# Decoder layer: the cross attention's values computed in the self attention, all rotation sums on GpSimd

## The diff under test

The values of the cross attention leave the steps. In the self attention, 16 units (`context_values`) project them for pairs of key head groups, with the context's columns as the stationary side, so that no transposes are needed; ScalarE copies each unit out of PSUM to a stage buffer and it goes to device memory (`v_store`). In the steps a load brings one half's values back, ScalarE rounds them and GpSimd makes the remainder. The context is loaded and split at n = 0 of the self attention, its second half in the upper half of the buffers of the normalized tokens, and later moved by a DMA. All five sums of the rotations (`combine`) are on GpSimd, where VectorE did two. The projections rotate over three PSUM banks, both transposes of probabilities use one, and the four output projections stand together at the end of a step; the softmax on VectorE goes by score half. The diff, cut to its core:

```diff
+        units_early = {1: 0, 2: 2, 5: 6, 7: 9, 11: 14}
+        units_late = {1: 1, 2: 3, 3: 4, 4: 5, 5: 7, 6: 8, 7: 10, 8: 11, 9: 12, 10: 13, 11: 15}
+        pair_splits = {3: 1, 6: 2, 9: 3}
...
+        def bank2(n):
+            return (PJ[0], PJ[1], TR[1], PJ[0], PJ[1])[n]
...
+        def load_pair(sp, f):
+            for i in range(2):
+                sp.dma_start(vg_raw[f % 2][:, i, :, :], wv_in[1 + 2 * f + i]).then_inc(vg_ld[f % 2], 16)
+        def load_values(sp, w, hf):
+            sp.dma_start(v_raw[hf][:, :, :], v_store[w][hf]).then_inc(v_ld[hf], 16)
...
+            for u in range(4 * GP):
+                f, v = divmod(u, 4)
+                hf, t = v // 2, v % 2 * 2
+                sp.wait_ge(vg_out, u + 1)
+                for i in range(2):
+                    sp.dma_start(v_store[2 * f + i][hf][:, t:t + 2, :], stage[u % 2][:, :, i, :]).then_inc(vg_kept[u % 2], 16)
+                if v == 3 and f + 2 < GP:
+                    load_pair(sp, f + 2)
+            load_kq(sp, 1)
...
-            with sp.Fori(2, G + 1) as w:
-                sp.wait_ge(w_lo, 6 * w)
-                load_qkv(sp, w)
-                sp.wait_ge(wo_lo, 4 * w)
-                load_wo(sp, w)
-            sp.wait_ge(w_lo, 6 * (G + 1))
+            with sp.Fori(1, G) as w:
+                sp.wait_ge(w_lo, 5 * w + 6)
+                load_kq(sp, w + 1)
+                sp.wait_ge(v_lo, 2 * w - 1)
+                load_values(sp, w, 0)
+                sp.wait_ge(wo_lo, 4 * w + 4)
+                load_wo(sp, w + 1)
+                sp.wait_ge(v_lo, 2 * w)
+                load_values(sp, w, 1)
...
+            def context_values(u):
+                f, v = divmod(u, 4)
+                hf = v // 2
+                if v == 0:
+                    pe.wait_ge(vg_lo, f + 1)
+                if u in (0, 2):
+                    pe.wait_ge(ctx_lo, NK * (hf + 1))
+                if u:
+                    pe.wait_ge(vg_out, u)
+                w = [vg_hi[:, :, :, :], vg_low[:, f % 2, :, :, :]]
+                for t in range(2):
+                    for k in range(NK):
+                        m = passes(PJ[1][:, t * QT:(t + 1) * QT], [h[:, k, tok(v % 2 * 2 + t)] for h in ctx[hf]],
+                                   [h[:, :, k, :] for h in w], k == 0, k == NK - 1)
+                m.then_inc(vg_mm, 1)
             def project2(i, hf, n):
-                m = NROPE * i
-                if n == 2:
-                    pe.wait_ge(a2.vT, count(i + 1))
-                elif above_zero(m + n - 2 if n > 2 else m):
-                    pe.wait_ge(a2.bank_free, count(m + n - 2 if n > 2 else m - 1 + n))
-                src = xT if n > 1 else cT[hf]
-                cols = half(hf) if n > 1 else slice(None)
+                read = NROPE * i + (-1, 0, 0, 1, 2)[n]
+                if above_zero(read):
+                    pe.wait_ge(a2.bank_free, count(read))
+                src = xT if n else cT[hf]
+                cols = half(hf) if n else slice(None)
                 for k in range(NK):
-                    t = passes(PJ[n % 2][:, :], [h[n][:, k, :] for h in w_pieces], [h[:, k, cols] for h in src],
+                    t = passes(bank2(n)[:, :], [h[n + 1][:, k, :] for h in w_pieces], [h[:, k, cols] for h in src],
                                k == 0, k == NK - 1)
                 t.then_inc(a2.proj, 1)
...
-            def turn_values2(i):
-                pe.wait_ge(a2.vT, count(i + 1))
-                if above_zero(TR2 * i - 1):
-                    pe.wait_ge(a2.tr_lo, count(TR2 * i - 1))
-                for t in range(4):
-                    m = nc.tensor.transpose(TR[0][:, tok(t)], vT2[:, tok(t)], ident)
-                m.then_inc(a2.tr, 1)
...
-            def step2(i, hf, first=False):
+            def step2(i, hf, w, first=False):
                 def projection(n):
                     if hf == 0:
-                        pe.wait_ge(w_lo, count(3 * i + 7 + n))
+                        pe.wait_ge(w_lo, count(5 * w + 7 + n))
                     project2(i, hf, n)
-                def projected(t):
-                    project_out2(i - 1, t)
-                for n in range(4):
-                    projection(n)
-                    if first and n == 0:
-                        pe.wait_ge(ln_lo, 2 * NT - 2)
-                        norm_transpose(2 * NT - 2)
+                projection(0)
+                if first:
+                    pe.wait_ge(ln_lo, 2 * NT - 2)
+                    norm_transpose(2 * NT - 2)
+                projection(1)
                 if not first:
                     turn_probs2(i - 1, 0)
+                projection(2)
+                if not first:
                     turn_probs2(i - 1, 1)
-                projection(4)
+                projection(3)
                 if not first:
                     attend2(i - 1, 0)
                     attend2(i - 1, 1)
-                projection(5)
-                if not first:
+                projection(4)
+                if first:
+                    project_out1(NT - 1)
+                else:
+                    attend2(i - 1, 2)
+                    attend2(i - 1, 3)
                     if hf == 1:
                         pe.wait_ge(wo_lo, count(2 * i + 6))
-                    projected(0)
-                    attend2(i - 1, 2)
-                    attend2(i - 1, 3)
-                    projected(1)
-                    projected(2)
-                if first:
-                    project_out1(NT - 1)
-                    pe.wait_ge(ln_lo, 2 * NT - 1)
-                turn_values2(i)
-                if not first:
-                    projected(3)
+                    for t in range(NO):
+                        project_out2(i - 1, t)
                 scores2(i, first)
...
+            def context_hi(c):
+                act.wait_ge(ctx_ld[c], 16)
+                for k in range(NK):
+                    rounded(ctx[c][0][:, k, :], ctx_raw[c][:, k, :]).then_inc(ctx_hi, 1)
+            def pair_hi(f):
+                act.wait_ge(vg_ld[f % 2], 32 * (f // 2 + 1))
+                if f:
+                    act.wait_ge(vg_mm, 4 * f)
+                rounded(vg_hi[:, :, :, :], vg_raw[f % 2]).then_inc(vg_split, 1)
+            def keep_context_values(u):
+                act.wait_ge(vg_mm, u + 1)
+                if u >= 2:
+                    act.wait_ge(vg_kept[u % 2], 32 * (u // 2))
+                nc.scalar.activation(stage[u % 2][:, :, :, :], PJ[1][:, :].rearrange("p (t i d) -> p t i d", t=2, i=2),
+                                     ACT.Copy).then_inc(vg_out, 1)
...
-                if n < 3:
-                    act.wait_ge(a.rope, count(3 * i + n + 1))
-                else:
-                    act.wait_ge(rope_late, count(2 * i + n - 2))
+                act.wait_ge(a.rope, count(NROPE * i + n + 1))
...
-            def keep_values2(i):
-                act.wait_ge(a2.proj, count(NPROJ * i + 1))
-                nc.scalar.activation(vT2, PJ[0][:, :], ACT.Copy).then_inc(a2.vT, 1)
-            def values_hi2(i):
-                act.wait_ge(a2.tr, count(TR2 * i + 1))
-                rounded(v2[0][:, :, :], TR[0][:, :].rearrange("p (b d) -> p b d", b=4)).then_inc(a2.tr_hi, 1)
+            def values_hi2(i, hf):
+                act.wait_ge(v_ld[hf], count(8 * i + 16 - 8 * hf))
+                if above_zero(NOU * i):
+                    act.wait_ge(a2.ou, count(NOU * i))
+                rounded(v2[0][:, :, :], v_raw[hf][:, :, :]).then_inc(v_hi, 1)
...
+            def pair_lo(f):
+                pool.wait_ge(vg_split, f + 1)
+                rest_of(vg_low[:, f % 2, :, :, :], vg_raw[f % 2], f32(vg_hi[:, :, :, :])).then_inc(vg_lo, 1)
...
+                if n == B:
+                    pool.wait_ge(a1.score, 2 * B)
+                    pool.wait_ge(vg_mm, 4 * GP)
+                    for h in range(2):
+                        nc.gpsimd.dma_start(c1T[h][:, :, :], ctx[1][h][:, :, :]).then_inc(ctx_kept, 16)
+                if n == 0:
                     context_lo(0)
-            context_lo(1)
+                    pair_lo(0)
+                    context_lo(1)
...
+            def values_lo2(i, hf):
+                pool.wait_ge(v_hi, count(i + 1))
+                rest_of(v2[1][:, :, :], v_raw[hf][:, :, :], f32(v2[0][:, :, :])).then_inc(v_lo, 1)
+            def step2(i, hf, w, first=False, last=False):
                 def next_piece(n):
                     if hf == 1 and not last:
-                        piece_rest(n, 3 * i + 9)
+                        piece_rest(n + 1, 5 * w + 10)
                 if not first:
                     normalize2(i - 1)
                 combine(i, hf, 0)
                 remainder(i, hf, 0)
                 combine(i, hf, 1)
+                lowest(i, hf, 0)
                 next_piece(0)
-                lowest(i, hf, 0)
                 remainder(i, hf, 1)
                 combine(i, hf, 2)
+                lowest(i, hf, 1)
                 next_piece(1)
-                for n in range(2, NROPE):
```

(144 more changed lines are left out.)

97 lines of the change are left out of this document (42 added, 55 removed).

## What the kernel has to compute

```python
def norm(x):  # over the last axis, eps 1e-5
    ...
# x: (16, 64, 512); context: (16, 64, 512); Wq, Wk, Wv, Wo of each attention
# self attention: 32 heads, 8 key heads, head 16, rotary, causal
x = x + self_attention(norm(x), Wq, Wk, Wv, Wo)

# cross attention: 32 query heads, 8 key heads, head 128
q = (norm(x) @ Wq).reshape(nb, q_len, 32, 128).transpose(0, 2, 1, 3)
k = (context @ Wk).reshape(nb, q_len, 8, 128).transpose(0, 2, 1, 3)
v = (context @ Wv).reshape(nb, q_len, 8, 128).transpose(0, 2, 1, 3)
q = q * cos + rotate_half(q) * sin
k = k * cos + rotate_half(k) * sin
k, v = repeat(k, 4, axis=1), repeat(v, 4, axis=1)
scores = where(mask == 0, -1e9, q @ k.T / sqrt(128))
x = x + (softmax(scores) @ v).transpose(0, 2, 1, 3).reshape(nb, q_len, 4096) @ Wo

# feed forward: row-wise int8 quantization, one product with int8 weights
x = x + quantized(norm(x)) @ qweight * iscale * wscale + bias
```

## The kernel as it stood

| what | value |
|---|---|
| median of 3 runs | 811.45 us (811.28 to 811.62) |
| the profiled execution: own time, span | 811.49 us, 809.7 us |
| TensorE (PE) busy | 725.3 us, 90% |
| VectorE (DVE) busy | 582.4 us, 72% |
| GpSimd (POOL) busy | 536.0 us, 66% |
| ScalarE (ACT) busy | 363.2 us, 45% |
| chain that ended last, by engine | PE 55%, DVE 20%, POOL 11%, issue 8%, ACT 4% |
| mean granted TensorE clock | 0.962 of full |

### One profiled run, no edit

The page is one execution under the profiler, slowest core; times in us unless marked ns, Lnnn a source line. Parts: engine busy times, 40 slices in busy tenths (PEclk is TensorE's granted clock), DMA queues, the critical chain, the costliest instruction groups (busy, mean ns, idle before and its releaser), DMA issues.

```text
span 809.7 us, 14039 instructions
## 1 busy us (share of the span) xinstructions
PE 725.3 (90%) x5024; PEld 586.5 (72%) x5024; DVE 582.4 (72%) x920; ACT 363.2 (45%) x934; POOL 536.0 (66%) x491
## 2 busy tenths in 40 slices
PE   5768998679599999999999999999999999999584
PEld 4658896567477777878777787877778778777451
DVE  5685668875486867668686766868676686868887
ACT  4587787663243434344343534433353443334332
POOL 3675767876586659558675955867595586756246
PEclk9898999989799999999999999999999999999796
DMA  8000000013042010201101020120102010000002
GB/s 319 2 1 2 1 2 14 26 66 117 6 138 71 10 53 0 78 0 52 66 12 52 0 78 0 52 68 10 52 0 78 0 52 13 0 26 1 1 24 81
DMA packets 9518, 32.80 MB, mean 41 GB/s; under 512 B 1296, under 2 KB 1424, under 8 KB 7056
## 3 DMA queue, kind: packets, MB, share of 16 engines
q1 hardware_dynamic: 9104, 31.37, 11.1%
q0 software_dynamic: 384, 1.05, 0.5%
HBM read 30.32 MB, written 2.10 MB: 40 GB/s over the span
## 4 chain that ended last, share of the span: by engine, by line
PE 55%; DVE 20%; POOL 11%; issue 8%; ACT 4%; DMA 2%; SPq 0%; POOLq 0%; DVEq 0%; ACTq 0%
PE bank L356 14%; PE bank L358 13%; PE bank L357 13%; PE bank L549 6%; POOL rot_sb L1093 3%; DVE o2l_sb L1324 2%; PE both L578 2%; DVE xn_sb L1216 2%; POOL xn_sb L965 2%; POOL q2l_sb L965 2%; DVE rot_sb L1314 1%; PE bank L471 1%; POOL rest_sb L965 1%; PE both L356 1%; PE both L358 1%
## 5 line engine op out<-in xcount | busy, mean ns | idle before, releaser
L356 PE MATMUL bank<-xTh_sb,wqh_sb 128*128 128x512 f32 (+1 forms) x320 | 123.0, 384 | 0.9 <-DVE xn_sb L1307 0.6
L357 PE MATMUL bank<-xTl_sb,wqh_sb 128*128 128x512 f32 (+1 forms) x320 | 119.6, 374 | 0.0
L358 PE MATMUL bank<-xTh_sb,wql_sb 128*128 128x512 f32 (+1 forms) x320 | 119.5, 374 | 0.0
L356 PE MATMUL bank<-woh_sb,o2h_sb 128*128 128x512 f32 x256 | 106.5, 416 | 13.7 <-DVE o2l_sb L1324 13.7
L357 PE MATMUL bank<-wol_sb,o2h_sb 128*128 128x512 f32 x256 | 101.9, 398 | 0.0
L358 PE MATMUL bank<-woh_sb,o2l_sb 128*128 128x512 f32 x256 | 101.8, 398 | 0.0
L1302 DVE TENSOR_TENSOR rot_sb<-bank,cos_sb 128x512 f32<-128x512 f32 x80 | 55.3, 692 | 54.5 <-PE bank L358 23.0
L1330 DVE TENSOR_TENSOR x_sb<-x_sb,bank 128x512 f32<-128x512 f32 x64 | 43.9, 687 | 57.4 <-PE bank L358 56.9
L1116 POOL TENSOR_TENSOR s_sb<-s_sb,rs_sb 128x512 f32<-128x512 f32 x30 | 30.7, 1044 | 73.7 <-DVE rs_sb L1433 73.7
L356 PEld LDWEIGHTS bank<-woh_sb,o2h_sb 128*128 128x128 f32 x256 | 48.6, 190 | 32.3 <-issue 16.6
L356 PEld LDWEIGHTS bank<-xTh_sb,wqh_sb 128*128 128x128 f32 x320 | 60.6, 189 | 14.7 <-issue 1.0
(11 more groups left out here) (221 smaller groups left out, 2358.8 us busy)
## 6 DMA issues: line engine op xcount, KB each, us to landing
wq_raw_sb<-wq SPq DMA_DIRECT2D x9, 1024.0 KB, 7.0
wo_raw_sb<-wo SPq DMA_DIRECT2D x8, 1024.0 KB, 4.7
wv_raw_sb<-wv SPq DMA_DIRECT2D x9, 256.0 KB, 2.7
wk_raw_sb<-wk SPq DMA_DIRECT2D x9, 256.0 KB, 3.0
x_sb<-x SPq DMA_DIRECT2D x8, 256.0 KB, 7.8
wq_raw_sb<-ctxT SPq DMA_DIRECT2D x2, 1024.0 KB, 5.0
out<-x_sb SPq DMA_DIRECT2D x8, 256.0 KB, 2.0
s_sb<-mask SPq DMA_DIRECT2D x4, 128.0 KB, 4.5
```

What stands on the lines that cost most here:

```text
L356: nc.tensor.matmul(o, lhs[0], rhs[0], start=first, stop=False)
L357: nc.tensor.matmul(o, lhs[0], rhs[1], start=False, stop=False)
L358: return nc.tensor.matmul(o, lhs[1], rhs[0], start=False, stop=last)
```

## Measured

The kernel after takes 830.33 us (median of 4 runs, 829.68 to 835.13) against 811.54 us before. One of the four runs took 835.13 us, the others 829.7 to 830.4. The profiled execution spans 828.2 us.

What follows compares the result with a forecast made beforehand. The prediction took TensorE to bind the steps before and GpSimd's chain to hold them after the change; 811.5 - 11 (steps) + 33 (self attention) - 5 (transition) = 828, lowered to 826 us, range 806 to 841.

Steps and rivals of the forecast that it cites:

- The last correction: Self attention's late part, 135 to 192 us: idle time there was to lower the sum from 828 to 826 us.
- TensorE would allow 32.1 us a step: Steps: without twelve products (2.8 us) and four transposes (about 0.45 us), TensorE would allow about 32.1 us a step.
- GpSimd would hold the steps at 36.0 us: Steps: scores wait for GpSimd's 25.1 us stretch; about 36.0 us with weight pieces, 33.3 without.
- the steps would win back 11 us: Steps: a pair takes 69.3 instead of 70.7 us, saving 11 us over seven and a half pairs.
- the self attention would grow by 33 us: Self attention: 384 half-width products, 45 us, less 12 us of TensorE idle time, add 33 us.
- the entry into the steps would give 5 us back: Transition: context's second remainder (3.87 us) and first values projection go, copy and wait give part back; minus 5 us.
- The rival: Steps: GpSimd's gaps and freer VectorE allow TensorE's 32.1 us, saving 50 us, near 791 us; chance of faster 0.18.

## Review

### Why the prediction of 826 us came close

The forecast was slower, 826 us in a range of 806 to 841; measured were 830.3 us. The direction and the mechanism in the steps were borne out; the closeness is partly luck: the steps won back 7 us more than forecast, the self attention and the entry into the steps cost 8 us more, and the two nearly cancelled. The last correction, 2 us down from a sum of 828 for idle time late in the self attention, went the wrong way.

**The main cause.** The change adds 45 us of products to a self attention in which TensorE had little idle time, which delays the steps by 36 us, and the steps return only 18 us of it, because GpSimd, with two more sums and the loaded values' remainder, ends after TensorE. TensorE's waits for GpSimd ahead of the scores grew from 9.1 to 39.8 us. With the two sums back on VectorE the kernel took 811.5 us, the time before within 0.3%; with the sums on GpSimd 830.3. The change without the sums, that is the values' move with its new order of products, was thus about even, and the 19 us are the price of the sums in the new steps: 16 us of waits, and the slower clock behind them. That it is the length of GpSimd's chain, and not the place of the sums, was shown with the sums left where they are and GpSimd's remainder of the values cut to a sixteenth, 1 us less a step: the kernel took 815.8 us. In the kernel before, the same move of the sums changed nothing (810.3 against 810.5 us), since GpSimd still had 1.7 us to spare there and VectorE's help to the output projection paid for the rest. Each part is about neutral by itself and the pair is not: taking some 3 us of TensorE's work out of a step consumed the slack that had hidden GpSimd.

**That TensorE would allow 32.1 us a step without the values projection.** Near, 0.9 us too long: with the sums back on VectorE, the steps that do not split weight pieces, in which TensorE no longer waited for GpSimd ahead of the scores, took 31.2 us from the end of one step's scores to the end of the next. The term had left out TensorE's waits for VectorE's part of the attention output, 13.7 us in the kernel before and 2.1 in the kernel after.

**That GpSimd would hold the steps at 36.0 us with weight pieces and 33.3 without.** (Every second step also splits weight pieces for the next group.) The mechanism was right: the scores waited for GpSimd in every step. Counted as the prediction counts, from the end of one step's scores to the end of the next, the steps took 35.6 and 32.65 us; from one softmax product to the next they took 35.05 and 33.25. Behind the 36.0 stand three misses. GpSimd's first sum starts 7.2 us after the scores' end (473.69 against 466.5), where I had 8.2 as before; VectorE, whose softmax the diff orders by score half, reaches the rotations 5.0 us after the scores' end instead of 5.9. The stretch from that sum to the last lowest part took 24.1 us where I had 25.1: my 22.6 us of before held two operations of 1.62 us that take 1.19 and 1.17 us once VectorE's two sums are gone. In the other direction I had left out the clock: behind TensorE's wait of 2.95 us the granted clock was 0.63 of full, and the scores took 4.2 us instead of 2.8. The Trainium skill, in "TensorE: Matmul & The Clock Gate", Part 1, says that activity releases the clock's throttle and that an idle array falls back to half rate; the trace agrees, with 0.63 behind 2.95 us of idle time and 1.00 behind 1.27. The length of the wait alone does not decide it: with the values' remainder cut to a sixteenth, six waits of 2.1 us were followed by scores of 2.8 us four times and of 4.2 or 4.3 us twice.

**That the steps would win back 11 us.** This term was too small: 17.9 us between the first and the fifteenth softmax product of GpSimd, 2.45 us a pair instead of 1.4. Of the difference 0.4 us a pair lies in the steps with pieces and 0.65 in the others.

**That the self attention would grow by 33 us.** It grew by 36.7 us up to its last score products. The reason given, 45 us of products against 12 us of idle time, held: with three quarters of the products left out, the kernel took 804.1 us, 26.2 less for 33.7 us of products. What was too small is the share that costs time: 37 us of 45 where I had 33, so the idle time took in 8 us and not 12.

**That the entry into the steps would give 5 us back.** This step failed. From the last score product of the self attention to the first softmax product of the steps took 68.1 us before and 67.8 after. I had counted the remainder of the context's second half as removed (3.87 us on the old chain) and named the copy that replaces it, but gave it no duration. It is 7.0 us on the new chain, and with half of it left out the kernel took 828.4 us, 2.0 less, and the entry 63.3 us. The profile of before had a price near it: 1 MB loads from device memory landed in 4.7 to 7.0 us.

**The rival, that GpSimd's gaps would let the steps reach 32.1 us, for 791 us.** It had the right hinge and too little weight on GpSimd's chain. In the steps without pieces the gaps did absorb most of it (a wait of 1.27 us is left); in those with pieces there were hardly any, and the wait is 2.95 us.

**What the experiments' expectations missed.** For the sums put back on VectorE I expected 803 us from a chain on GpSimd that gets 2.6 us shorter a step; the kernel took 811.5. In the steps without pieces TensorE's wait did vanish. In those with pieces the chain got only 0.8 us shorter (23.3 us against 24.1) and started 0.7 us later. Two of GpSimd's operations took 1.65 and 1.63 us there instead of 1.19 and 1.17, GpSimd had one more wait of 0.74 us for ScalarE, and TensorE still waited 2.4 us. The same holds the other way for the sums moved to GpSimd in the kernel before: I expected 2.6 us more, and the chain grew by 1.7.

### What to carry to other kernels

Work taken off the busiest engine pays only down to the next chain: lay that chain out in order of time, from the event that starts it, and compare its end with the new end of the busiest engine, step kind by step kind. Do not judge a move of work from a full engine to another by the kernel as it is, if another part of the same change removes the slack that would hide it; time the parts alone and together. When work is moved to an earlier stage to fill gaps, sum that stage's idle time first: here a stage with 12 us of idle time in 97 was to take in most of 45 us of products.

### What the runs showed of the hardware

An elementwise operation of VectorE with both inputs in SBUF can be held up by GpSimd for longer than one of GpSimd's operations. The remainder of the values took between 0.69 and 6.0 us on VectorE with the same shape; the four long ones (6.0 us) spanned four whole operations of GpSimd, of 1.1 to 1.3 us, in a row and ended within 0.6 us of GpSimd's first idle moment. Where it took 1.39 us, GpSimd's next operation was a long one, 1.61 instead of 1.17 us; where it took 0.69 us, GpSimd's operation that started 0.04 us behind it took 1.8 instead of 1.3. Reads of PSUM on VectorE kept 0.69 us beside the same GpSimd work. The Trainium skill, in "SBUF — State Buffer", under "SBUF: two separate sides", describes a port pair that the two engines lock for a whole instruction, the other blocking fully. The trace agrees on who is affected; here VectorE was blocked for up to 6.0 us, across several of GpSimd's instructions.

The same effect accounts for why a sum moved from VectorE can cost GpSimd less than its own 1.28 us: in the kernel before, two sums lengthened GpSimd's chain by 1.7 us instead of 2.6. With the sums on VectorE, two of GpSimd's operations in a step with pieces take 1.62 us, in the kernel before (at 456.29 and 460.25, with VectorE's sums at 456.00 and 460.11) as in the kernel after with its two sums put back (1.65 and 1.63). With the sums on GpSimd, the same operations take 1.17 to 1.19 us in both kernels. Two times 0.45 us is the missing 0.9.
